# Attention scores contracted over 32 rows per head instead of 128 zero-padded rows

### Which function is being tuned?

```
xn = layernorm(x)
q  = xn @ Wq                      # 16 query heads of 8 channels
k, v = xn @ Wk, xn @ Wv           # 8 key heads, each shared by 2 query heads
a_dot = softmax(q k^T / sqrt(8)) @ v           # per sequence and head, 512 x 512 scores
a_mem = (elu(q) @ memory) / (elu(q) @ memory_norm)
s = a_dot * (1 - w) + a_mem * w                # w = sigmoid(memory_weight)
g = silu(top-2-of-8 mixture of experts (xn))   # 128 -> 512 -> 128, exact gelu
out = x + s * g
```

### Which lines change?

The keys of four heads are packed on the 128 partitions of one tile `k_rot` without zeros, and each score matmul reads only the 32 partitions of its head, of keys and of queries. The number of matmuls, their output shapes and PSUM banks stay. The order in which the sixteen maxima of a unit are taken changes: `MAX_J` gives the head of the n-th one, so that scores next to each other in TensorE's order belong to different heads. The four ScalarE operations that add ones to the zero-padded tile become one, and the memset of the tile has a quarter of the elements. `max_bank` and `score_bank` are as before.

```
--- before.py
+++ after.py
@@ -116,6 +116,15 @@
 def score_bank(u, n):
 
     return (4, 5, 2, 3)[n % 4] if no_block(u + 1) else 4 + n % 2
+
+
+MAX_J = (2, 2, 3, 3, 2, 0, 1, 3, 1, 0, 2, 0, 1, 3, 1, 0)
+
+
+def max_tile(n):
+
+    j = MAX_J[n]
+    return MAX_J[:n].count(j), j
 
 
 def max_bank(u, n):
@@ -176,7 +185,7 @@
         q_split = sb("q_split", [P, 2, 2, SEQ], F32R)
         k_split = sb("k_split", [KVH * DH, 2, 2, SEQ], F32R)
         q_stack = sb("q_stack", [P, 4, SEQ], F32R)
-        k_zero = sb("k_zero", [P, 2, 4, SEQ], F32R)
+        k_rot = sb("k_rot", [P, 2, SEQ], F32R)
         v_pair = sb("v_pair", [P, 2, TPB, 4 * VW + 23])
         neg_max = sb("neg_max", [P, 2, 16])
         m_hi = sb("m_hi", [16, P], F32R)
@@ -320,7 +329,7 @@
 
                 for j in range(4):
                     for row, n in ((0, HL), (HL, DH)):
-                        sp.dma_start(k_zero[32 * j + row:32 * j + row + n, sp_pair % 2, j, :].bitcast(F32),
+                        sp.dma_start(k_rot[32 * j + row:32 * j + row + n, sp_pair % 2, :].bitcast(F32),
                                      k_rows[bass.ds(pair * 4 + j, 1), 0:n].rearrange("a r s -> (a r) s"))\
                           .then_inc(k_in[sp_pair % 2], 16)
 
@@ -398,7 +407,7 @@
                 if st == 6:
 
                     sp.wait_ge(zeros_stored, 16 * (BLOCKS + 1))
-                    sp.wait_ge(ones_set, 4)
+                    sp.wait_ge(ones_set, 1)
                     sp.wait_ge(rows_stored[0], 16 * ROW_STORES * 3)
                     load_keys(0, 0)
                     load_queries(0, 0)
@@ -422,7 +431,7 @@
             pool.memset(q_stack[:].bitcast(F32), 0.0).then_inc(setup, 1)
             pool.memset(values[:], 1.0).then_inc(setup, 1)
             pool.memset(v_pair[:], 0.0).then_inc(setup, 1)
-            pool.memset(k_zero[:].bitcast(F32), 0.0).then_inc(setup, 1)
+            pool.memset(k_rot[:].bitcast(F32), 0.0).then_inc(setup, 1)
             pool.wait_ge(rstd_ready, 1)
             for b in range(BATCH):
                 for t in range(b * TPB + 3, (b + 1) * TPB):
@@ -509,10 +518,7 @@
             A = nc.scalar
             act.wait_ge(in_w, 16 * W_LOADS)
             act.wait_ge(setup, 4)
-            for j in range(4):
-                r = slice(32 * j, 32 * j + 32)
-                A.activation(k_zero[r, :, j, :], k_zero[r, :, j, :].bitcast(F32), ACT.Identity, bias=k_one[r])\
-                    .then_inc(ones_set, 1)
+            A.activation(k_rot[:], k_rot[:].bitcast(F32), ACT.Identity, bias=k_one).then_inc(ones_set, 1)
             act.wait_ge(var_ready, 1)
             A.activation(std[:], mv[:, :, 1], ACT.Sqrt, bias=eps[:]).then_inc(std_ready, 1)
             A.activation(tanh_w[:], mw[:], ACT.Tanh, scale=0.5).then_inc(mw_ready, 1)
@@ -732,7 +738,7 @@
             def maxima(st, t, ns):
 
                 for n in ns:
-                    c, j = n // 4, n % 4
+                    c, j = max_tile(n)
                     dve.wait_ge(s_psum, t * 16 + (n + 1))
                     if n == 0 and st >= 2:
                         dve.wait_ge(mt_psum, t - 1)
@@ -910,20 +916,20 @@
                         pe.wait_ge(p_ready, u * 16 + (n - 1))
                     elif st >= 1:
                         pe.wait_ge(yt_ready, BLOCKS)
-                    T.matmul(ps[:, score_bank(st, n), :], k_zero[:, (st // 2) % 2, j, P * c:P * (c + 1)],
-                             q_stack[:, st % 4, :], start=True, stop=True).then_inc(st_psum, 1)
+                    T.matmul(ps[:, score_bank(st, n), :], k_rot[32 * j:32 * j + 32, (st // 2) % 2, P * c:P * (c + 1)],
+                             q_stack[32 * j:32 * j + 32, st % 4, :], start=True, stop=True).then_inc(st_psum, 1)
 
             def scores(st, t, ns):
 
                 for n in ns:
-                    c, j = n // 4, n % 4
+                    c, j = max_tile(n)
 
                     if st >= 1:
                         pe.wait_ge(max_ready, t * 16 + (n - 1))
                     elif n >= 4:
                         pe.wait_ge(max_ready, n - 3)
-                    T.matmul(ps[:, max_bank(st, n), :], q_stack[:, st % 4, P * c:P * (c + 1)],
-                             k_zero[:, (st // 2) % 2, j, :], start=True, stop=True).then_inc(s_psum, 1)
+                    T.matmul(ps[:, max_bank(st, n), :], q_stack[32 * j:32 * j + 32, st % 4, P * c:P * (c + 1)],
+                             k_rot[32 * j:32 * j + 32, (st // 2) % 2, :], start=True, stop=True).then_inc(s_psum, 1)
 
             def sums(st, u, c, pairs):
```

### What did one profiled run look like?

One profiled execution on the slowest core, in us unless ns is written; L12 is line 12 of the kernel. 1 busy time (PEld: TensorE's weight loads), 2 busy tenths in 40 slices (PEclk: granted clock), 3 DMA queues, 4 the chain that ended last, 5 costly groups with the idle time before them and its releaser, 6 DMA issues.

```text
span 699.5 us, 12292 instructions
## 1 busy us (share of the span) xinstructions
PE 621.1 (89%) x3524; PEld 376.5 (54%) x3524; DVE 552.3 (79%) x1114; ACT 476.9 (68%) x930; POOL 385.4 (55%) x284
## 2 busy tenths in 40 slices
PE   0846589997999999999999999999999999999945
PEld 0723344445666666666666666666666644444412
DVE  5686688765888888888888888888888878888816
ACT  4625316664878788877878887787888756666664
POOL 4427757535355664445566444556654427778840
PEclk9969859998999999999999999999999999999987
DMA  8927642223373133433323333332333012234213
GB/s 245 238 59 217 172 139 69 63 90 100 113 211 92 56 95 101 116 104 97 90 57 94 99 115 104 97 95 63 93 92 116 29 38 77 77 51 60 36 23 120
DMA packets 59371, 70.02 MB, mean 100 GB/s; under 512 B 14528, under 2 KB 43456, under 8 KB 59328
## 3 DMA queue, kind: packets, MB, share of 16 engines
q1 hardware_dynamic: 51648, 61.07, 30.5%
q0 software_dynamic: 7680, 8.43, 5.7%
HBM read 45.28 MB, written 23.67 MB: 99 GB/s over the span
## 4 chain that ended last, share of the span: by engine, by line
PE 57%; DVE 14%; POOL 12%; issue 6%; DMA 5%; SPq 3%; ACT 1%; DVEq 0%; POOLq 0%; ACTq 0%
PE ps L925 13%; PE ps L913 11%; POOL xs L487 11%; PE ps L937 10%; DVE neg_max L739 5%; PE ps L953 3%; PE ps L971 3%; PE ps L972 3%; PE ps L973 3%; PE ps L954 3%; PE ps L955 3%; DMA k_rows<-k_split 2%; DVE att L777 1%; PE ps L1077 1%; PE ps L1072 1%
## 5 line engine op out<-in xcount | busy, mean ns | idle before, releaser
L739 DVE TENSOR_REDUCE neg_max<-ps 128x1 f32<-128x512 f32 x512 | 333.5, 684 | 74.2 <-PE ps L925 73.6
L563 ACT ACTIVATE probs<-ps 128x512 f32<-128x512 f32 x512 | 277.6, 604 | 151.6 <-PE ps L913 150.7
L925 PE MATMUL ps<-k_zero,q_stack 128*128 128x512 f32 x512 | 218.0, 439 | 11.8 <-DVE neg_max L739 9.5
L913 PE MATMUL ps<-q_stack,k_zero 128*128 128x512 f32 x512 | 209.6, 429 | 15.5 <-ACT probs L563 10.3
L476 POOL TENSOR_TENSOR h_lo<-scratch,h_hi 128x512 fp32r<-128x512 f32 x40 | 51.7, 1292 | 175.5 <-DVE h_hi L801 175.5
L913 PEld LDWEIGHTS ps<-q_stack,k_zero 128*128 128x128 f32 x512 | 97.9, 192 | 91.3 <-ACT probs L563 73.1
L925 PEld LDWEIGHTS ps<-k_zero,q_stack 128*128 128x128 f32 x512 | 98.9, 195 | 76.5 <-DVE neg_max L739 60.6
L937 PE MATMUL ps<-probs,v_pair 128*32 128x512 f32 x1024 | 136.9, 607 | 0.7 <-ACT probs L563 0.7
L472 POOL TENSOR_TENSOR w_lo<-scratch,w_hi 128x1024 fp32r<-128x1024 f32 x40 | 95.5, 2387 | 3.1
L487 POOL DMA_INDIRECT xs<-y_slots,slots x64 | 80.1, 1252 | 20.5 <-issue 18.8
L469 POOL TENSOR_TENSOR w_hi<-scratch,consts 128x1024 fp32r<-128x1024 f32 x40 | 76.7, 1918 | 21.5 <-DMA scratch<-x_slots 18.6
(11 more groups left out here) (113 smaller groups left out, 692.6 us busy)
## 6 DMA issues: line engine op xcount, KB each, us to landing
scratch<-in_w_experts SPq DMA_DIRECT2D x40, 512.0 KB, 3.6
x_slots<-q_stack SPq DMA_DIRECT2D x20, 258.0 KB, 7.4
scratch<-x_slots SPq DMA_DIRECT2D x20, 258.0 KB, 4.5
y_slots<-scratch SPq DMA_DIRECT2D x20, 256.0 KB, 2.2
q_stack<-q_rows SPq DMA_DIRECT2D x128, 36.0 KB
q_rows<-q_split SPq DMA_DIRECT2D x16, 256.0 KB
xs<-in_x SPq DMA_DIRECT2D x8, 256.0 KB, 5.0
k_rows<-k_split SPq DMA_DIRECT2D x16, 128.0 KB
```

The lines of the kernel that those rows point to most:

```text
L563: A.activation(probs[:, n % 8, :], ps[:, score_bank(st, n), :], ACT.Exp, scale=SCALE).then_inc(p_ready, 1)
L739: V.tensor_reduce(neg_max[:, st % 2, 4 * j + c:4 * j + c + 1], ps[:, max_bank(st, n), :], AX.X, ALU.max, negate=True).then_inc(max_ready, 1)
L913: T.matmul(ps[:, score_bank(st, n), :], k_zero[:, (st // 2) % 2, j, P * c:P * (c + 1)], q_stack[:, st % 4, :], start=True, stop=True).then ...
L925: T.matmul(ps[:, max_bank(st, n), :], q_stack[:, st % 4, P * c:P * (c + 1)], k_zero[:, (st // 2) % 2, j, :], start=True, stop=True).then_i ...
```

### How long did it take before?

| | |
|---|---|
| median of three runs | 700.61 us |
| profiled execution, span | 699.5 us |
| TensorE matmul / weight load busy | 621.1 us (89%) / 376.5 us (54%) |
| VectorE busy | 552.3 us (79%) |
| ScalarE busy | 476.9 us (68%) |
| GpSimd busy | 385.4 us (55%) |
| share of the chain that ended last: PE, DVE, POOL | 57%, 14%, 12% |

### What was predicted before the run?

TensorE was taken to bound the twenty expert-block steps. Per step, -1.4 us in the four-chunk loop and +1.8 us around lone scores, minus a little slack, gave about +0.25 us, +5 us in twenty: 705 us, range 680 to 722.

### Did it help?

Change in run time: +7.1%.

The changed kernel takes 749.38 us (median of four runs, 748.71 to 750.55) against 700.18 us: a ratio of 1.0708, 95% interval 1.0693 to 1.0723. The profiled execution has a span of 747.5 us, 48.0 us more than before.

What follows compares the result with a forecast made beforehand.

Steps and rivals of the forecast that it cites:

- the twenty block steps: The steps that carry an expert block, paced by TensorE: net about +0.25 us a step, +5 us in all.
- The steps without a block: Attention steps at the end, taken to hide behind the gathers on GpSimd and so left unpriced.
- The full granted clock: TensorE in steps with an expert block: busy 49.35 us of 50 at full clock in the old profile.
- The price of one change of array shape: First score after L937 takes 0.43 us instead of 0.23: 0.20 us of drained pipeline per change.
- the sum of the changes: 18 new array-shape changes counted by program order in each step with an expert block, 3.6 us a step.
- the part with the four lone scores: Between the expert matmuls, where nothing overlaps: half of the new shape changes, +1.8 us a step, minus a little slack.
- the loop of four chunks: Part of an expert-block step where overlapping groups win; maxima and exponentials cap the net gain at about 1.4 us.
- Slower: Predicted direction for the whole kernel, at 705 us, with chance 0.51 (faster 0.42, same 0.07).
- The other side: Strongest counter-case: changing row groups costs no drain, lone scores stay free, 1.4 us or more gained a step; about 672 us.

### Why was the prediction wrong?

Steps of this kind stand ahead of the first block and behind the last, and together they cost 17.7 + 47.3 = 65.0 us, against 17.0 us that the twenty block steps gained. With whole-array scores put back in those steps alone, the clock there was 1.00 again, a step took 13.97 us and the kernel 687.89 us, 0.9833 times the one before (0.9794 to 0.9873).

- **The steps without a block were put at nothing, as hidden behind the gathers on GpSimd.** This is the step that failed. The gathers, 64 indirect transfers behind the last block, end where they did, to within 3 us (last one started at 674.6 us, before at 672.1), but the attention steps beside them grew by half and took over: GpSimd's share of the chain that ended last fell from 12% to 1%. The steps ahead of the first block weren't priced at all and delayed its first weight split from 150.5 to 168.2 us. Slack that hides a few microseconds doesn't hide a clock that halves.
- **The full granted clock was taken as given.** This is why that step failed. The forecast read 1.00 in the old profile and carried it over to a kernel that uses the array differently. The clock fell near 574 us, behind the last expert matmul (started at 561.3 us) and the last transposes of expert results (565.7 us), and never came back for long. Being occupied did not raise it: in a run with every score on one row group (the same 32 of the array's rows), so that no two scores overlapped, TensorE was busy 50.00 of 50 us at 0.50. Nor did the order of heads matter: with the 32 rows in the old order the clock was 0.50 in these steps as well. Whole-array matmuls added to them brought stretches of 1.00 back. In one such stretch a piece of a step took 9.97 us, the added matmuls taken off, that takes 15.30 us at half the clock and took 10.01 us with whole-array scores. The page "TensorE: Matmul & The Clock Gate" of the Trainium skill says in its Part 1 that "the default state is throttled, and activity releases the throttle". This trace shows two levels (0.50 and 1.00, a weighted sum of 1.86 and 0.99 us), but in the run with one row group TensorE was occupied for 50.00 of 50 us and stayed at the lower one, so there being occupied did not release it.
- **The twenty block steps were to lose 0.25 us each.** They gained 0.85 us each on the average (422.1 to 405.1 us for twenty). The price of one change of array shape was right: a lone 32-row score takes 0.43 us instead of 0.23, and the expert matmul behind it 0.31 instead of 0.12. The Trainium skill's page "TensorEngine Tiling (Array Packing)", under Key Properties, says that changing the tiling mode drains TensorE, and that different tiles can run in parallel. The trace agrees with both: the first matmul behind a change takes 0.20 us longer, and four scores start within 0.17 us. What was mis-sized is the sum of the changes, put at 18 x 0.20 = 3.6 us: with every score on one row group, so with the changes and no overlap, a block step took 22.90 us, 2.6 more than before. Why it was not 3.6 was not tested. In the part with the four lone scores between the expert matmuls the forecast was +1.8 us and one step showed +1.32 (6.12 to 7.44 us). In the rest of the step, the loop of four chunks where the overlapping scores stand, it was -1.4 us and one step showed -1.99 (14.22 to 12.23 us).
- **Slower.** The direction came out right by luck, for the wrong reason: +5 us were forecast from shape changes, and +65 us came with the clock, of which the part that was priced gave 17 back.
- **The other side, about 672 us if a change of shape costs nothing.** It costs 0.20 us, and the block steps gain in spite of it; with whole-array scores and the full clock in the steps without a block, the kernel takes 688 us.

What stays open is what exactly raises the clock. In the changed kernel it rose between 171 and 172 us, in a stretch of output transposes, four overlapped scores and a weighted sum, before the first expert matmul at 176.4 us. And no run held the full clock throughout in the steps without a block with 32-row scores, so what those steps would take then is known only for the piece of 9.97 us, itself a lower bound, since the added matmuls may have covered waits. Beside expert matmuls, too, the 32 rows did not always keep the clock: in the old order of heads it was 0.86 from 300 to 350 us, and the twenty block steps took 453.7 us in place of 405.1; why it fell there was not tested.

### What carries over to other kernels?

Before TensorE's matmuls are cut to fewer rows, ask for each stage what whole-array work is left there: the same change gained 0.85 us a step beside expert matmuls, with neighbours in an order that lets them overlap, and lost 7.25 us a step (21.20 - 13.95) without them. Price each stage with the granted clock as something that the change can move, and look at that column of the new profile first; matmuls that weren't touched and still take nearly twice the time (1.86 us for 0.99) are its sign. Here the good version was the split one, 32 rows beside the expert matmuls and 128 zero-padded rows elsewhere, at 687.89 us.

### What was not expected of the hardware?

In the run with every score on one row group, TensorE stayed at a granted clock of 0.50 while busy 50.00 of 50 us, with score matmuls of 512 columns over 32 rows and weighted sums back to back. At half the clock a 32-row score starts 0.43 us after the one ahead of it in its row group (three in 1.28 us), and in the changed kernel a weighted sum of eight passes takes 1.86 us; at the full clock these are 0.23 and 0.99 us.
